# Householder step of an eigensolver: pairs (v, gu - 2av) and (gu, v) in place of w and v, sums moved between engines, and one reciprocal per block in the eigenvector formula

**Profile.** The page is one execution under the profiler, slowest core; times in us unless marked ns, Lnnn a source line. Parts: engine busy times, 40 slices in busy tenths (PEclk is TensorE's granted clock), DMA queues, the critical chain, the costliest instruction groups (busy, mean ns, idle before and its releaser), DMA issues. The chain is left out here.

```text
span 10763.1 us, 269974 instructions
## 1 busy us (share of the span) xinstructions
PE 6009.0 (56%) x90804; PEld 4967.1 (46%) x90804; DVE 8475.1 (79%) x44490; ACT 2828.6 (26%) x12101; POOL 2062.7 (19%) x6666
## 2 busy tenths in 40 slices
PE   5888888887777666666555555550000001017866
PEld 5777777776666666555444444430000000004433
DVE  6788888888888888888888888887888898982122
ACT  2222222222222222322333333320223342511100
POOL 1111111111111111122222222221112243610000
PEclk5555555555555555555555555555555555558988
DMA  0000000000000000000000000000000000000000
GB/s 21 1 1 1 1 1 1 1 1 1 1 1 1 1 1 1 1 1 1 1 1 1 1 1 1 1 3 1 0 0 0 0 0 0 0 0 9 18 16 16
DMA packets 103541, 30.35 MB, mean 3 GB/s; under 512 B 81587, under 2 KB 99763, under 8 KB 102838
## 3 DMA queue, kind: packets, MB, share of 16 engines
q1 hardware_dynamic: 102838, 23.96, 1.0%
HBM read 17.31 MB, written 6.64 MB: 2 GB/s over the span
## 5 line engine op out<-in xcount | busy, mean ns | idle before, releaser
L394 PEld LDWEIGHTS banks<-xe,parts 128*128 128x128 bf16 x78336 | 2418.7, 106 | 440.2 <-issue 246.9
L394 PE MATMUL banks<-xe,parts 128*128 128x3 bf16 x78336 | 2399.7, 167 | 320.8 <-DVE parts L180 190.0
L405 PE MATMUL banks<-dots,ones 128*128 128x1 f32 x2048 | 600.3, 362 | 1376.1 <-DVE dots L142 1376.1
L405 PEld LDWEIGHTS banks<-dots,ones 128*128 128x128 f32 x2048 | 512.8, 311 | 1529.7 <-DVE dots L142 1529.7
L446 POOL TENSOR_TENSOR column<-B,corr 128x8 f32<-128x8 f32 (+7 forms) x1024 | 202.6, 198 | 3515.5 <-DVE corr L238 3515.5
L1262 PE MATMUL row<-ident,key 128*128 128x128 f32 x48 | 11.8, 428 | 1528.9 <-DVEq L1197 1528.9
L407 PE MATMUL banks<-dots,ones 128*128 128x1 f32 x2048 | 600.5, 362 | 267.5 <-DVE dots L142 267.5
L403 PE MATMUL banks<-cpart,ones 128*128 128x32 f32 (+3 forms) x2048 | 708.7, 447 | 52.8 <-DVE cpart L215 46.9
L1262 PEld LDWEIGHTS row<-ident,key 128*128 128x128 f32 x48 | 9.4, 223 | 1533.5 <-DVEq L1197 1533.5
L407 PEld LDWEIGHTS banks<-dots,ones 128*128 128x128 f32 x2048 | 513.1, 311 | 355.1 <-DVE dots L142 355.1
L364 ACT ACTIVATE minus_gu<-u,minus_g 128x8 f32<-128x8 f32 (+7 forms) x1024 | 304.9, 298 | 1355.8 <-POOL u L454 1355.8
(11 more groups left out here) (626 smaller groups left out, 15402.8 us busy)
## 6 DMA issues: line engine op xcount, KB each, us to landing
B<-in_adj_dram SPq DMA_DIRECT2D x2, 4096.0 KB, 13.4
B<-in_x_dram SPq DMA_DIRECT2D x8, 512.0 KB, 7.3
out_dram<-B SPq DMA_DIRECT2D x8, 512.0 KB, 6.4
colidx<-index_dram SPq DMA_DIRECT2D x1, 513.0 KB, 3.9
etab_all<-e_row SPq DMA_DIRECT2D x1, 512.5 KB, 3.4
tmp<-scr SPq DMA_DIRECT2D x1, 512.0 KB, 5.1
v_dram<-VW SPq DMA_DIRECT2D x16, 32.0 KB, 2.4
B<-v_dram SPq DMA_DIRECT2D x1, 512.0 KB, 3.6
```

Source lines behind the costliest of these rows:

```text
L394: last = nc.tensor.matmul(av[:, bo, 0:SPLIT], parts[:, k, bi, bo * P:(bo + 1) * P], xe[:, bi, :], start=(k == 0 and bi == kb), stop=(k == ...
L405: nc.tensor.matmul(f_ps, ones[:, :], dots[:, :], start=True, stop=True).then_inc(f_ready, 1)
```

**Old kernel.**

- time, median of 3: 10756.44 us
- profiled execution, its own time: 10764.89 us
- span of that execution: 10763.1 us
- busy: VectorE, TensorE matmul: 8475.1 us (79%), 6009.0 us (56%)
- busy: ScalarE, GpSimd: 2828.6 us (26%), 2062.7 us (19%)
- granted TensorE clock, mean: 0.544 of full speed

**Computes.**

```python
def _L0_gnn_ref(features, A, W1, b1, W2, b2):
    deg = jnp.sum(A, axis=0) + jnp.sum(A, axis=1) - jnp.diagonal(A)
    d_inv_sqrt = jnp.where(deg > 0, jax.lax.rsqrt(deg), 0.0)
    L_norm = d_inv_sqrt[:, None] * (jnp.diag(deg) - A) * d_inv_sqrt[None, :]
    _, U = jnp.linalg.eigh(L_norm)                    # 1024 x 1024, float32
    agg = jnp.einsum('mn,bnd->bmd', U.T, features)    # features: 8 x 1024 x 128
    h = jax.nn.relu(agg @ W1 + b1)
    return jnp.einsum('nm,bmd->bnd', U, h @ W2 + b2)
x = _layernorm(x + _L0_gnn_ref(x, adj, ...))
x = _layernorm(x + _L1_gnn_ref(x, L1_gnn_W, adj, ...))
```

**Patch.** In the reduction the panel keeps the pairs (v, gu - 2av) and (gu, v), where it kept v and w = gu - av on both sides. The column that the next step's panel products read (`WVn`) is then -gu, which ScalarE writes directly; the column with 2av is formed by ScalarE (`twice_a`) and GpSimd (`store_w`). VectorE no longer forms a and w, the norm of x, the pivot element of x and the sum u'v: ScalarE squares and sums x, GpSimd makes the pivot element, and GpSimd derives the second dot product from the first. The one-column sums of TensorE stand at the start of the step for n <= 5 (at n >= 6 they stay behind the first block row), and the panel's sums follow them, or the second block row for n >= 6. For n <= 5 VectorE does the panel products ahead of splitting x into bf16 parts, and the corrections between the small operations. In `merge`, one reciprocal of num x den replaces two, with further products on VectorE and one on GpSimd.

```diff
+                    def panel_products():
+                        dve.wait_ge(x_new, t + 1)
+                        dve.wait_ge(v_stored, 2 * t + 2)
+                        if t:
+                            dve.wait_ge(gu_ready, t)
+                        ch.step(TT(prod[:, 0:w, B], WVn[:, 0:w, B], x[:, B].rearrange("p (o b) -> p o b", o=1).to_broadcast([P, w, n]), ALU.mult))
+                        V.tensor_reduce(cpart[:, 0, 0:w], prod[:, 0:w, B], AX, ALU.add).then_inc(cpart_ready, 1)
+
+                    def split_x():
+                        dve.wait_ge(x_new, t + 1)
+                        ch.done(TT(x_rest[:, B], x[:, B], xe[:, B, 0], ALU.subtract))
+                        ch.step(TT(xe[:, B, 1], x[:, B], xe[:, B, 0], ALU.subtract))
+                        TT(xe[:, B, 2], x_rest[:, B], xe[:, B, 1], ALU.subtract).then_inc(x_ready, 1)
+
+                    def correct():
+                        dve.wait_ge(w_done, t + 1)
+                        dve.wait_ge(c_ready, t + 1)
+                        TT(prod2[:, B, :, 0:w], VW[:, B, 0:w].rearrange("p b (o n) -> p b o n", o=1).to_broadcast([P, n, 2, w]),
+                           c_ps[:, 0:2 * w].rearrange("p (q o n) -> p q o n", q=1, o=2).to_broadcast([P, n, 2, w]), ALU.mult).then_inc(vw_read, 1)
+
+                    def sum_correction():
+                        dve.wait_ge(vw_read, t + 1)
+                        V.tensor_reduce(corr[:, B, :], prod2[:, B, :, 0:w], AX, ALU.add).then_inc(corr_ready, 1)
+
+                    if n <= C_FIRST:
+                        panel_products()
+                        split_x()
+                    else:
+                        split_x()
+                        panel_products()
...
+                    if n <= C_FIRST:
+                        correct()
                     dve.wait_ge(sn_ready, t + 1)
                     STT(out=v[:, kb:kb + 1], in0=unit, scalar=sn[:, 0:1], in1=x[:, kb:kb + 1], op0=ALU.mult, op1=ALU.add).then_inc(v_ready, 1)
+                    has_pair = ch.done(STT(out=pair[:, 1:2], in0=sn[:, :], scalar=al_ps, in1=sn[:, :], op0=ALU.add, op1=ALU.mult))
+                    if n <= C_FIRST:
+                        sum_correction()
                     dve.wait_ge(zero_ready, t + 1)
-                    ch.step(STT(out=pair[:, 1:2], in0=sn[:, :], scalar=al_ps, in1=sn[:, :], op0=ALU.add, op1=ALU.mult))
+                    ch.reach(has_pair)
                     TS(pair[:, :], pair[:, :], zero[:, 0:1], None, ALU.max).then_inc(g_ready, 1)
-
-                    dve.wait_ge(w_stored, t + 1)
-                    dve.wait_ge(c_ready, t + 1)
-                    TT(prod2[:, B, :, 0:w], VW[:, B, 0:w].rearrange("p b (o n) -> p b o n", o=1).to_broadcast([P, n, 2, w]),
-                       c_ps[:, 0:2 * w].rearrange("p (q o n) -> p q o n", q=1, o=2).to_broadcast([P, n, 2, w]), ALU.mult).then_inc(vw_read, 1)
+                    if n > C_FIRST:
+                        correct()
                     dve.wait_ge(g_ready, t + 1)
                     V.reciprocal(rec[:, :], pair[:, :]).then_inc(rec_ready, 1)
-                    dve.wait_ge(vw_read, t + 1)
-                    V.tensor_reduce(corr[:, B, :], prod2[:, B, :, 0:w], AX, ALU.add).then_inc(corr_ready, 1)
+                    if n > C_FIRST:
+                        sum_correction()
...
-                    has_rax = ch.done(STT(out=rax[:, B], in0=ax[:, B], scalar=r[:, 0:1], in1=zc[:, B], op0=ALU.mult, op1=ALU.subtract))
-                    ch.reach(has_rax)
-                    has_y = ch.done(TT(y[:, B], rax[:, B], below, ALU.mult))
-                    dve.wait_ge(u_ready, t + 1)
-                    rows_sum(u[:, B], v[:, B], dots2[:, :], junk4[:, B]).then_inc(dots2_ready, 1)
-                    ch.reach(has_y)
+                    ch.step(STT(out=rax[:, B], in0=ax[:, B], scalar=r[:, 0:1], in1=zc[:, B], op0=ALU.mult, op1=ALU.subtract))
+                    ch.step(TT(y[:, B], rax[:, B], below, ALU.mult))

                     dve.wait_ge(f_ready, t + 1)
                     STT(out=x[:, B], in0=xg[:, B], scalar=f_ps, in1=y[:, B], op0=ALU.mult, op1=ALU.add).then_inc(x_new, 1)
-                    has_xe0 = ch.done(STT(out=xe[:, B, 0], in0=xg[:, B], scalar=f_ps, in1=y[:, B], op0=ALU.mult, op1=ALU.add))
-                    dve.wait_ge(x_new, t + 2)
-                    rows_sum(x[:, B], x[:, B], part[:, 1:2], junk2[:, B]).then_inc(part_ready, 1)
-                    ch.reach(has_xe0)
-                    ch.done(TT(x_rest[:, B], x[:, B], xe[:, B, 0], ALU.subtract))
-                    has_xe1 = ch.done(TT(xe[:, B, 1], x[:, B], xe[:, B, 0], ALU.subtract))
-                    if j + 1 < P:
-                        TT(part[:, 0:1], x[:, kb:kb + 1], ident[:, j + 1:j + 2], ALU.mult).then_inc(part_ready, 1)
-                    elif n > 1:
-                        TT(part[:, 0:1], x[:, kb + 1:kb + 2], ident[:, 0:1], ALU.mult).then_inc(part_ready, 1)
-                    else:
-                        V.memset(part[:, 0:1], 0.0).then_inc(part_ready, 1)
-                    ch.reach(has_xe1)
-                    TT(xe[:, B, 2], x_rest[:, B], xe[:, B, 1], ALU.subtract).then_inc(x_ready, 1)
-                    dve.wait_ge(s2_ready, t + 1)
-                    dve.wait_ge(gu_ready, 2 * t + 2)
-                    ch.step(TS(a[:, :], s2_ps, rec[:, 1:2], hg[:, 0:1], ALU.mult, ALU.mult))
-                    STT(out=minus_wcol(B, s, i), in0=v[:, B], scalar=a[:, 0:1], in1=minus_gu[:, B], op0=ALU.mult, op1=ALU.add).then_inc(w_done, 1)
...
+    def twice_a(t):
+        act.wait_ge(gg_ready, t + 1)
+        act.wait_ge(s2_ready, t + 1)
+        nc.scalar.activation(minus_2a[:, :], s2_ps, ACT.Identity, scale=minus_gg[:, 0:1]).then_inc(a_ready, 1)
...
+                    act.wait_ge(x_new, t + 1)
+                    nc.scalar.activation(junk2[:, B], x[:, B], ACT.Square, accum_out=part[:, 1:2]).then_inc(norm_ready, 1)
+                    if not first:
+                        twice_a(t - 1)
                     if n > 1:
-                        act.wait_ge(x_new, t + 1)
-                        act.wait_ge(w_done, t + 1)
...
-                    copy(hg[:, :], rec[:, 1:2], 0.5).then_inc(gu_ready, 1)
                     act.wait_ge(tabled, 3 * t + 3)
                     act.wait_ge(u_ready, t + 1)
-                    nc.scalar.activation(minus_gu[:, B], u[:, B], ACT.Identity, scale=minus_g[:, 0:1]).then_inc(gu_ready, 1)
-                    act.wait_ge(v_stored, 2 * t + 4)
-                    act.wait_ge(w_done, t + 2)
-                    copy(wcol(B, s, i), minus_wcol(B, s, i), -1.0).then_inc(w_stored, 1)
+                    nc.scalar.activation(minus_gucol(B, s, i), u[:, B], ACT.Identity, scale=minus_g[:, 0:1]).then_inc(gu_ready, 1)
+            twice_a((pan + 1) * PW - 1)
...
+                    def sums():
+                        pe.wait_ge(pivot_ready, t + 1)
+                        pe.wait_ge(norm_ready, t + 1)
+                        nc.tensor.matmul(banks[:, 4, 0:2], ones[:, :], part[:, :], start=True, stop=True).then_inc(sum_ready, 1)
+
+                    def panel_sums():
+                        pe.wait_ge(row_ready, t + 1)
+                        pe.wait_ge(cpart_ready, t + 1)
+                        nc.tensor.matmul(c_ps[:, 0:2 * w], ones[:, :], cpart[:, :, 0:w], start=True, stop=True).then_inc(c_ready, 1)
+
+                    if n <= C_FIRST:
+                        sums()
+                        panel_sums()
...
-                        if n >= 6 and bo == kb:
-                            pe.wait_ge(part_ready, 2 * t + 2)
-                            nc.tensor.matmul(banks[:, 4, 0:2], ones[:, :], part[:, :], start=True, stop=True).then_inc(sum_ready, 1)
-                        if bo == late:
-                            pe.wait_ge(row_ready, t + 1)
-                            pe.wait_ge(cpart_ready, t + 1)
-                            nc.tensor.matmul(c_ps[:, 0:2 * w], ones[:, :], cpart[:, :, 0:w], start=True, stop=True).then_inc(c_ready, 1)
+                        if n > C_FIRST and bo == kb:
+                            sums()
+                        if n > C_FIRST and bo == kb + 1:
+                            panel_sums()
...
+    def store_w(t, B, n, s, i):
+        pool.wait_ge(v_stored, 2 * t + 4)
+        pool.wait_ge(a_ready, t + 1)
+        G.tensor_tensor(av_twice[:, B], vcol(B, s, i), minus_2a[:, 0:1].to_broadcast([P, n]), ALU.mult).then_inc(twice_ready, 1)
+        pool.wait_ge(gu_ready, t + 1)
+        pool.wait_ge(twice_ready, t + 1)
+        G.tensor_tensor(wcol(B, s, i), av_twice[:, B], minus_gucol(B, s, i), ALU.subtract).then_inc(w_done, 1)
...
+                    G.tensor_tensor(part[:, 0:1], x[:, kb:kb + 1], ident[:, j:j + 1], ALU.mult).then_inc(pivot_ready, 1)
+                    pool.wait_ge(v_stored, 2 * t + 2)
+                    if t:
+                        pool.wait_ge(gu_ready, t)
```

(89 more changed lines are left out.)

15 lines of the change are left out of this document (4 added, 11 removed).

**Estimate beforehand.** A chain of 1024 dependent steps bounds the reduction, TensorE without a gap at n = 8, VectorE at n <= 5. About 230 us less 30 us, plus 60 us in the merges, gives 260 us, so 10500 us; range 10380 to 10640 us.

**Outcome.** The edit saved 2.9% of the run time.

The changed kernel took 10454.95 us (median of 4) against 10768.28 us before; the ratio is 0.9713, 95% interval 0.9691 to 0.9736. It is 2.9% faster. The profiled execution took 10446.82 us, its span is 10445.0 us. (One execution of the kernel before took 14393.8 us. The ratio leaves it out; the median of 10768.28 us has it among its four, and without it the median is 10756.44 us.)

What follows compares the result with a forecast made beforehand.

Steps and rivals of the forecast that it cites:

- 30 us off: Reduction: 30 us taken off its gain of about 230 us, for new GpSimd and ScalarE operations in order with old ones.
- At n = 8 nothing changes: Reduction, n = 8: TensorE works without a gap and the tail to its next start keeps its length; no gain expected.
- n = 7 gains 0.05 us a step: Reduction, n = 7: about 0.05 us a step expected to be gained.
- n = 6 gains 0.25 us a step in all: Reduction, n = 6, where TensorE follows closely: 0.25 us a step counted in all, with earlier corrections and panel sums.
- At n <= 5 VectorE bounds: Reduction steps at n <= 5: VectorE was taken to be what bounds the step.
- From x to the reciprocal of the root, 2.13 us fall to about 1.65 us: Shown reduction step: without the norm, the pivot, a and w on VectorE, 2.13 us falls to about 1.65 us.
- 0.3 us is gained at n = 5 and 4, 0.2 at n = 3, 0.1 below: Gain a step from new x to the root's reciprocal at n <= 5, shrinking with n and w.
- TensorE's two sums in a row become the gate there: At about 1.65 us, TensorE's second dot product, behind three GpSimd operations, then norm and pivot, become the gate.
- Corrections placed early and panel sums taken early: Takes off most of VectorE's 148 us wait ahead of the first correction product; 0.2 to 0.05 us a step, n = 5 to 2.
- The merges gain 60 us: Merges: one reciprocal less per block against added products; a net 60 us estimated with the four narrower levels.
- The rival: Root waits every step for the longer GpSimd and ScalarE chain, 0.2 us x 1024 less 60 us: 10900 us; slower by over 2%: 0.05.

**Why the time fell, and where the prediction was right and wrong.**

The time fell by 2.9%, from 10768.28 to 10454.95 us. In the profiled executions, whose spans differ by 318 us, 279 us come from the 640 steps with n <= 5, 23 us from n = 6 and 64 us from behind the reduction; n = 8 and 7 gave 47 us back. Below, w is the number of columns in the panel products, x the start of the write of the new x, and the step has two stretches that matter: from x to the reciprocal of the root, and from the scale of v (`sn`), which follows that reciprocal, to the dot product v'Av. The step's sums are the product on TensorE that adds up the norm and the pivot over the partitions; the root needs them.

The main cause is at n <= 5: the reciprocal of the root comes 1.59 us after x there (1.69 us at n = 5, w = 64), where it came 1.76 to 2.28 us after it (0.44 us less at n = 5, 0.18 us less at n = 1). Three parts of the change were needed for this and for the rest of the gain: a and w are no longer formed on VectorE, TensorE takes the panel's sums ahead of the matrix products, and the corrections stand before the small operations. With two operations of the size of those for a and w put back on VectorE the kernel took 10656.07 us (+201). With the corrections put behind the small operations again it took 10634.16 us (+179), and with the panel's sums late as well 10822.29 us, 0.6% slower than the kernel before, although VectorE still formed neither a nor w. With w gone from VectorE, ScalarE's copy of it no longer stands ahead of the root either, and the root starts 0.2 us sooner behind the step's sums (0.1 us at n = 1); that is read from the traces, and no run puts it back. The costs of 201, 179 and a further 188 us add up to more than the 279 us gained, so they overlap: a part that is taken away becomes the gate itself. The work taken off VectorE was needed, but with the rest of the change in place and the old order of the corrections and sums it bought nothing.

Four more parts were not taken back by themselves: the panel's sums late with the corrections early; the norm and the pivot of x, which also left VectorE (at n = 4, w = 64 VectorE ends its last split as the reciprocal starts, so by these rows putting them back would cost time there too); the panel products ahead of the bf16 split; and at n <= 5 the second dot product on GpSimd with the corrections early.

Point by point:

- Forecast 10500 us, range 10380 to 10640 us, faster: the time came 45 us below the forecast, inside the range. That it came so near is partly luck, as two misses cancelled: the steps with n <= 5 gained 279 us where the sum has about 190 us before its 30 us off, and the steps with n >= 6 lost 25 us where it has a gain of about 38 us.
- *At n = 8 nothing changes, since the tail between TensorE's end and its next start keeps its length, and n = 7 gains 0.05 us a step.* Wrong. The distance from x to TensorE's next product grew from 0.93 us to between 1.14 and 1.18 us, and the two block columns lost 47 us. The forecast looked at the operations that leave VectorE's tail, and not at what now ends late beside it. The second dot product comes from GpSimd, a product and a sum after u, and TensorE takes its sum over partitions ahead of the next step's products: it started 0.08 us after x before and starts 0.51 us after it now at n = 8, w = 64. Formed on VectorE again at n >= 6, the kernel took 10413.44 us (-42). And GpSimd's row product, which no longer waits for w, runs beside the bf16 split and lengthens it: held until the split was done, on top of that, 10379.79 us (-75 in all), with the distance back at 0.93 us. In the profiled executions 64 of the 75 us lie at n >= 6, and the block columns at n = 8 and 7 take 2252.5 us, where they took 2258.4 us before the change.
- *n = 6 gains 0.25 us a step in all.* It gained 0.18 us. The wait for the panel's sums gave 0.25 us on average between the scale of v and the dot product, and the later root took 0.07 us back.
- *At n <= 5 VectorE bounds.* True in part. Before the change VectorE was late at the larger w (by 0.43 us at n = 5, w = 64); in 12 of the 20 pairs of n and w the reciprocal started 0.03 us behind the root's end, so there the root held it.
- *From x to the reciprocal of the root, 2.13 us fall to about 1.65 us in the step at n = 4; averaged over w, 0.3 us is gained at n = 5 and 4, 0.2 at n = 3, 0.1 below.* The stretch at n = 4, w = 64 fell to 1.59 us, but the averages were too small: 0.44, 0.38, 0.32, 0.27 and 0.18 us at n = 5 to 1. The gain did not vanish where VectorE had slack, because the root itself starts 0.2 to 0.3 us earlier at every w. The term that was missing is ScalarE's order: before, the root stood behind the copies of the w column and of v and started 0.24 to 0.25 us after its sums had ended (0.14 us at n = 1), now 0.04 us after. About 0.1 us more comes from the sums, which end earlier because the second dot product ahead of them starts 0.01 us after x and not 0.10 us. This is read from the medians of the two traces; no run takes ScalarE's queue alone.
- *TensorE's two sums in a row become the gate there.* Nearly. At n = 4 the second dot's product starts 0.01 us after x and ends at 0.60 us, and the step's sums start at 0.70 us, after the pivot from GpSimd and the norm from ScalarE, which end 0.50 and 0.56 us after x. So the sums start 0.69 us behind the second dot's start; with the corrections put behind the small operations, where the second dot came late and the sums had only TensorE to wait for, it was 0.67 us. The two gates lie 0.02 us apart.
- *Corrections placed early and panel sums taken early gain 0.2 to 0.05 us at n = 5 to 2.* VectorE's wait of 148.0 us ahead of the first correction product did go, down to 4.1 us. The size was off: from the scale of v to the dot product 0.41 us were gained at n = 5 and 0.29 us at n = 4 on average over w, 0.02 and 0.01 us at n = 3 and 2, and at n = 1 0.03 us were lost. And an effect was missed: with the corrections early GpSimd's column, u and second dot end early enough to let the sums pass. With them late the stretch from x to the root grew by 0.2 us; the second dot product moved to VectorE in that kernel took 79 us off it (10634.16 to 10554.96 us).
- *The merges gain 60 us.* Right: all behind the reduction is 63.6 us shorter, and the widest merge shows 31.4 us of it in its rows. (In the six other runs with these merges all behind the reduction took 3447.5 to 3460.3 us, against 3461.8 us in the changed kernel, so 64 us is the low end.)
- *30 us off for new operations that stand in order with the old ones.* The right kind of loss, but it fell on n = 8 and 7 with 47 us, and not on the steps that were counted as gaining.

The rival (the root waits in every step for the longer GpSimd and ScalarE chain, 10900 us) did not come about at n <= 5, where the root starts earlier than before; at n = 8 and 7 it comes up to 0.26 us later, for the reasons above.

**What to carry to other kernels.**

In a chain across engines, taking work off the busiest engine pays only as far as the next late arrival allows: list, for each semaphore of the chain, who ends second, and reorder that too. An engine that takes its queue in order turns a late side result into a late main result, as ScalarE's copy of the w column held the root for 0.2 us, so an operation that only the next step's bookkeeping needs belongs behind what the chain needs. When a wait is removed from a helper engine, look at which operations it will now run beside.

**What the runs showed of the hardware.**

A VectorE operation with two inputs in SBUF was held by a GpSimd product that ran beside it: the bf16 splits of 128x8 took 0.30 and 0.32 us, ending 0.02 and 0.03 us behind the GpSimd product, and 0.17 us when that product was kept away. The same happened the other way in the changed kernel at n = 8: the small product with the mask, 0.20 us when no such product ran beside it, took 0.73 us beside VectorE's panel product of 0.68 us, which had started 0.01 us earlier, and ended 0.06 us behind it:

```profile
958.68 0.68 DVE L218 TENSOR_TENSOR prod<-WVn,x 128x512 f32<-128x512 f32 x1
958.69 0.73 POOL L473 TENSOR_TENSOR minus_below<-x,nmask 128x8 f32<-128x8 f32 x1
```

The Trainium skill, page "SBUF — State Buffer", section "SBUF: two separate sides", states that VectorE and GpSimd share a pair of ports which is locked by whichever starts first, and that an operation of VectorE with two SBUF inputs takes part in it. The section says so of a GpSimd operation that reads SBUF, as these do, and has the other one blocked until the first is done. The rows above agree as to which one is held. The held operation ended 0.02 to 0.06 us behind the other, which is less than its own 0.17 or 0.20 us, so here not all of its time lay behind the lock.

A sum on ScalarE by its accumulator came as two instructions: at n = 8 the square took 0.21 us and the read of the accumulator another 0.19 us, so that the norm was there 0.57 us after the start of the write of x (966.29 to 966.86).
